# Moving an eviction to ScalarE and re-laying three mixing outputs over two column tiles

## The edit

The two freq outputs of the mixing, of 512 columns each, are computed as two halves of 256 columns on column tiles 2 and 3, both parts beside each other in `ps_mix`, so that one ScalarE operation on 64 partitions squares both, released by a semaphore of its own (`freq_ps`). GpSimd adds the two parts on 64 partitions. The Fourier output moves to tiles 2 and 3 of `ps_c0`, and is evicted in two operations instead of one, as is the root. ScalarE evicts both row pairs of the first convolution; VectorE's eviction and its semaphore `c0_sb` are gone. The squares come ahead of the first convolution's eviction in ScalarE's order.

```diff
-                for evicted in (c0_sb, c0a_sb, sq_sb, fft_sb):
+                for evicted in (c0a_sb, sq_sb, fft_sb):
                     pe.wait_ge(evicted, before(b))
...
+                def mixed(half):
+                    return slice(px.start + half * 2 * N, px.start + (half + 1) * 2 * N)
+
+                def freq(part):
+                    for half in range(2):
+                        last = mm(ps_mix[(2 + half) * G:(3 + half) * G, part * 2 * N:(part + 1) * 2 * N],
+                                  cur_freq[n % 2][0:C + NP, part * G:(part + 1) * G],
+                                  mixin[slot][0:C + NP, 0, mixed(half)], start=True, stop=True)
+                    return last
+
                 conv_tap(0)
-                mm(ps_mix[2 * G:3 * G, :], cur_freq[n % 2][0:C + NP, 0:G], mixin[slot][0:C + NP, 0, px],
-                   start=True, stop=True)
-                mm(ps_mix[3 * G:4 * G, :], cur_fft[n % 2][:, :], mixin[slot][:, 1, px],
-                   start=True, stop=(s > 0))
+                freq(0)
                 conv_tap(1)
+                freq(1).then_inc(freq_ps, 1)
                 conv_tap(2).then_inc(c0_ps, 1)
                 for half in range(2):
-                    part = slice(px.start + half * 2 * N, px.start + (half + 1) * 2 * N)
-                    last = mm(ps_c0[(2 + half) * G:(3 + half) * G, 0:2 * N], cur_freq[n % 2][0:C + NP, G:2 * G],
-                              mixin[slot][0:C + NP, 0, part], start=True, stop=True)
+                    last = mm(ps_c0[(2 + half) * G:(3 + half) * G, 0:2 * N], cur_fft[n % 2][:, :],
+                              mixin[slot][:, 1, mixed(half)], start=True, stop=(s > 0 or half == 1))
...
             def squares(b):
-                act.wait_ge(mix_ps, done(b))
+                act.wait_ge(freq_ps, done(b))
...
-                act.activation(sq[G:2 * G, 0, :], ps_mix[2 * G:3 * G, :], ACT.Square)
-                for half in range(2):
-                    op = act.activation(sq[G:2 * G, 1, half * 2 * N:(half + 1) * 2 * N],
-                                        ps_c0[(2 + half) * G:(3 + half) * G, 0:2 * N], ACT.Square)
-                op.then_inc(sq_sb, 1)
+                act.activation(sq[2 * G:4 * G, :, :], ps_mix[2 * G:4 * G, :].rearrange("p (a b) -> p a b", a=2),
+                               ACT.Square).then_inc(sq_sb, 1)
...
             def fft_strip(n, b, k):
                 act.wait_ge(win_sb, window_free(b))
-                act.activation(dr[2 * G:3 * G, k * ROWS:(k + 1) * ROWS, :], strip(ps_mix[3 * G:4 * G, :]),
-                               ACT.Identity, bias=cur_bf[n % 2][2 * G:3 * G, 0:1]).then_inc(fft_sb, 1)
+                act.wait_ge(mix_ps, done(b))
+                for half in range(2):
+                    row = k * ROWS + 2 * half
+                    op = act.activation(dr[2 * G:3 * G, row:row + 2, :],
+                                        strip(ps_c0[(2 + half) * G:(3 + half) * G, 0:2 * N]),
+                                        ACT.Identity, bias=cur_bf[n % 2][2 * G:3 * G, 0:1])
+                op.then_inc(fft_sb, 1)
...
             def magnitudes(b, k):
                 act.wait_ge(sum_sb, done(b))
-                act.activation(dr[G:2 * G, k * ROWS:(k + 1) * ROWS, :], strip(sq[G:2 * G, 0, :]),
-                               ACT.Sqrt).then_inc(abs_sb, 1)
+                for half in range(2):
+                    row = k * ROWS + 2 * half
+                    op = act.activation(dr[G:2 * G, row:row + 2, :], strip(sq[(2 + half) * G:(3 + half) * G, 0, :]),
+                                        ACT.Sqrt)
+                op.then_inc(abs_sb, 1)
...
-                act.activation(dr[0:G, k * ROWS:(k + 1) * ROWS:2, :], strip(ps_c0[0:G, 0:2 * N]), ACT.Identity,
-                               bias=b0c[0:G, 0:1]).then_inc(c0a_sb, 1)
+                for odd in range(2):
+                    op = act.activation(dr[0:G, k * ROWS + odd:(k + 1) * ROWS:2, :],
+                                        strip(ps_c0[odd * G:(odd + 1) * G, 0:2 * N]), ACT.Identity,
+                                        bias=b0c[0:G, 0:1])
+                op.then_inc(c0a_sb, 1)
...
+                    squares(t)
                     first_rows(t, k)
-                    squares(t)
                     fft_strip(n, t, k)
...
-                pool.tensor_tensor(sq[G:2 * G, 0, :], sq[G:2 * G, 0, :], sq[G:2 * G, 1, :],
+                pool.tensor_tensor(sq[2 * G:4 * G, 0, :], sq[2 * G:4 * G, 0, :], sq[2 * G:4 * G, 1, :],
                                    ALU.add).then_inc(sum_sb, 1)
...
-                    dve.wait_ge(c0_ps, done(t))
-                    dve.wait_ge(win_sb, window_free(t))
-                    ts(dr[0:G, k * ROWS + 1:(k + 1) * ROWS:2, :], strip(ps_c0[G:2 * G, 0:2 * N]),
-                       b0c[G:2 * G, 0:1], None, ALU.add).then_inc(c0_sb, 1)
...
-                dve.wait_ge(c0_sb, done(t))
```

More of the change, by code:

```diff
@@ L232, in build @@
         planes_sb = [carve(5, N) for _ in range(WAYS)]
-        sq = carve(2, PX)
+        sq = carve(2, 2 * N)
         table_load = sb("table_load", [1, 1])
@@ L286, in build @@
         h_ps, h_sb = sem("h_ps"), sem("h_sb")
-        x0_sb, c0_ps, c0_sb = sem("x0_sb"), sem("c0_ps"), sem("c0_sb")
-        mix_ps, sq_sb, sum_sb = sem("mix_ps"), sem("sq_sb"), sem("sum_sb")
+        x0_sb, c0_ps = sem("x0_sb"), sem("c0_ps")
+        mix_ps, freq_ps, sq_sb, sum_sb = (sem(nm) for nm in ("mix_ps", "freq_ps", "sq_sb", "sum_sb"))
         abs_sb, fft_sb = sem("abs_sb"), sem("fft_sb")
@@ L303, in build @@
         credits = [(s, 1) for s in (t_ps, t_sb, ht_ps, ht_sb, y_ps, y_sb,
-                                    h_ps, h_sb, x0_sb, c0_ps, c0_sb, mix_ps, sq_sb, sum_sb, abs_sb,
+                                    h_ps, h_sb, x0_sb, c0_ps, mix_ps, freq_ps, sq_sb, sum_sb, abs_sb,
                                     fft_sb, c0a_sb, dif_sb, low_sb, c2_ps, e_sb, last_sb,
@@ L752, in conv_tap @@
                     return last
+                def mixed(half):
[6 more added lines that the diff above has]
+                    return last
                 conv_tap(0)
-                mm(ps_mix[2 * G:3 * G, :], cur_freq[n % 2][0:C + NP, 0:G], mixin[slot][0:C + NP, 0, px],
-                   start=True, stop=True)
-                mm(ps_mix[3 * G:4 * G, :], cur_fft[n % 2][:, :], mixin[slot][:, 1, px],
-                   start=True, stop=(s > 0))
+                freq(0)
                 conv_tap(1)
+                freq(1).then_inc(freq_ps, 1)
                 conv_tap(2).then_inc(c0_ps, 1)
                 for half in range(2):
-                    part = slice(px.start + half * 2 * N, px.start + (half + 1) * 2 * N)
-                    last = mm(ps_c0[(2 + half) * G:(3 + half) * G, 0:2 * N], cur_freq[n % 2][0:C + NP, G:2 * G],
-                              mixin[slot][0:C + NP, 0, part], start=True, stop=True)
+                    last = mm(ps_c0[(2 + half) * G:(3 + half) * G, 0:2 * N], cur_fft[n % 2][:, :],
+                              mixin[slot][:, 1, mixed(half)], start=True, stop=(s > 0 or half == 1))
                 if s == 0:
-                    last = mm(ps_mix[3 * G:4 * G, 0:N], b1rows[:, :], row0[:, :],
+                    last = mm(ps_c0[2 * G:3 * G, 0:N], b1rows[:, :], row0[:, :],
                               start=False, stop=True)
```

## The program it belongs to

```python
x_0, x_05, x_1 = thirds of the channels (32 each)
x_0 = _group_conv(x_0, conv0_w[None] * Y0[..., None, None], conv0_b, 1)      # 3x3, gated weights
Fre = _frft2d(x_05, ...)
Mix = _group_conv(concat(Fre.real, Fre.imag), conv05_w * Y, conv05_b, 0)     # 1x1
IFRFT = jnp.abs(_frft2d(complex(Mix[:, :C1], Mix[:, C1:]), ...)) / (H * W)
fre = jnp.fft.rfft2(x_1)
mix = _group_conv(concat(fre.real, fre.imag), conv1_w * Y1, conv1_b, 0)      # 1x1
x_1 = jnp.fft.irfft2(complex(mix[:, :C0], mix[:, C0:]), s=(H, W))
out = jnp.concatenate([x_0, IFRFT, x_1], axis=1)
out = conv_general_dilated(out, conv2_w, pad 1) + conv2_b                    # 3x3, 96 to 96
x = x + out
```

## Where the time went without the edit

| | before |
|---|---|
| profiled execution | 3600.22 us |
| its span | 3598.2 us |
| TensorE busy | 3474.1 us, 97% |
| VectorE busy | 2979.8 us, 83% |
| ScalarE busy | 2689.6 us, 75% |
| GpSimd busy | 1388.9 us, 39% |
| DMA, mean | 238 GB/s |

### Profiler output for the unedited kernel

The page is one execution under the profiler, slowest core; times in us unless marked ns, Lnnn a source line. Parts: engine busy times, 40 slices in busy tenths (PEclk is TensorE's granted clock), DMA queues, the critical chain, the costliest instruction groups (busy, mean ns, idle before and its releaser), DMA issues. The chain is left out here.

```text
span 3598.2 us, 121464 instructions
## 1 busy us (share of the span) xinstructions
PE 3474.1 (97%) x44972; PEld 2226.2 (62%) x44972; DVE 2979.8 (83%) x8746; ACT 2689.6 (75%) x5850; POOL 1388.9 (39%) x904
## 2 busy tenths in 40 slices
PE   5899999999999999999999999999999999999877
PEld 3666666666666666666666666666666666666444
DVE  5588888898888989888898888888888898877776
ACT  2688777787877778787787878778787787877664
POOL 1033434334333444334344343434344343344444
PEclk9999999999999999999999999999999999999989
DMA  7899999999898999999999898999989999889654
GB/s 222 238 262 239 254 239 256 241 260 251 231 269 230 252 262 241 253 242 257 234 264 253 234 268 225 258 248 249 260 233 257 236 255 259 212 216 234 168 156 115
DMA packets 797754, 857.58 MB, mean 238 GB/s; under 512 B 63590, under 2 KB 661300, under 8 KB 797172
## 3 DMA queue, kind: packets, MB, share of 16 engines
q1 hardware_dynamic: 797172, 849.82, 89.0%
HBM read 576.81 MB, written 272.76 MB: 236 GB/s over the span
## 5 line engine op out<-in xcount | busy, mean ns | idle before, releaser
L780 PE MATMUL bank<-tb,u 96*32 96x256 f32 x27648 | 1611.2, 382 | 37.3 <-DVE arena L1316 37.0
L1091 POOL TENSOR_TENSOR arena<-arena 32x512 f32<-32x512 f32 x512 | 672.4, 1313 | 2138.3 <-ACT arena L960 2129.2
L780 PEld LDWEIGHTS bank<-tb,u 96*32 96x32 f32 x27648 | 854.6, 110 | 640.1 <-issue 91.2
L750 PE MATMUL bank<-arena,cur_w 128*32 128x256 f32 x6144 | 761.1, 382 | 31.5 <-ACT arena L950 14.1
L995 ACT ACTIVATE dr<-bank,b0c 32x256 f32<-32x256 f32 x512 | 237.0, 463 | 643.6 <-PE bank L750 638.9
L1334 DVE SCALAR_TENSOR_TENSOR arena<-dr 96x256 f32<-96x256 f32 x513 | 442.1, 862 | 285.4 <-ACT dr L977 280.5
L750 PEld LDWEIGHTS bank<-arena,cur_w 128*32 128x32 f32 x6144 | 361.4, 110 | 321.6 <-issue 37.1
L725 PE MATMUL bank<-gmat,tsb 128*128 128x256 f32 x2048 | 528.4, 381 | 4.8 <-ACT arena L986 4.3
L757 PE MATMUL bank<-arena,cur_fft 128*32 128x512 f32 x1024 | 532.2, 601 | 0.0
L755 PE MATMUL bank<-arena,cur_freq 101*32 101x512 f32 x1024 | 532.1, 601 | 0.0
L1063 POOL TENSOR_TENSOR arena<-arena 128x1024 f32<-128x1024 f32 (+1 forms) x193 | 457.9, 2373 | 15.1
(11 more groups left out here) (153 smaller groups left out, 5506.3 us busy)
## 6 DMA issues: line engine op xcount, KB each, us to landing
planes<-arena SPq DMA_DIRECT2D x512, 320.0 KB, 4.3
arena<-planes SPq DMA_DIRECT2D x256, 384.0 KB
stat_raw<-in_x SPq DMA_DIRECT2D x182, 512.0 KB, 5.6
arena<-in_x SPq DMA_DIRECT2D x704, 128.0 KB, 4.6
arena<-in_x SPq DMA_DIRECT2D x176, 384.0 KB, 4.9
out<-arena SPq DMA_DIRECT2D x176, 384.0 KB, 4.2
arena<-in_x SPq DMA_DIRECT2D x256, 256.0 KB, 4.9
arena<-planes SPq DMA_DIRECT2D x256, 256.0 KB
```

The lines of the kernel that those rows point to most:

```text
L750: last = mm(ps_c0[odd * G:(odd + 1) * G, 0:2 * N], cur_w0[n % 2][:, dw, odd, :], here[:, :, dw:dw + N], start=(dw == 0), stop=(dw == 2))
L780: last = mm(bank[j * G:(j + 1) * G, w * 2 * N:(w + 1) * 2 * N], u2[:, m, dw, third * G:(third + 1) * G], tb[:, g % 2, m, 2 * quarter:2 * q ...
L1091: pool.tensor_tensor(sq[G:2 * G, 0, :], sq[G:2 * G, 0, :], sq[G:2 * G, 1, :], ALU.add).then_inc(sum_sb, 1)
```

## Expected

TensorE was taken to bound almost the whole run, idling only in the last 36 strips; about 25 us gained there (36 x 0.7) and 2 us at the start gave 3573 us, range 3553 to 3592.

## Timing with the edit

The edit hardly moved the run time (+0.3%).

The changed kernel takes 3610.01 us (median of 20 runs) against 3599.84 us before (median of 20): a ratio of 1.003 with a 95% interval of 1.0022 to 1.0038. It is 10 us slower, where 3573 us were forecast.

The account below looks back on a forecast made before the run.

Parts of the forecast that it names:

- Some 476 of the 512 strips were to show no difference: Strips before the last 36: TensorE's columns unchanged, added matmuls run beside others; no difference, 0.01 us per strip would be 5 us.
- The strongest way to the other side: ScalarE becomes every strip's serial resource, delaying transforms' operands: 0.05 us in each of 476 strips, 3610 us; slower over 0.2%: 0.07.
- The last strips were to gain some 25 us: Last 36 strips, where no further image is transformed: 36 x 0.7, about 25 us.
- 5.9 and 5.2: Length in us of one late strip: about 5.9 before the change, 5.2 expected after it.
- the sum held fixed: Late-strip estimate: TensorE's own work, at most 4.65 us per strip, was the floor; 5.2 expected between it and 5.9.
- The gain was to come from taking the odd rows' eviction off VectorE: Late strips: eviction waits behind the previous strip's windows; ScalarE does it behind the squares, cutting the loop; VectorE loses 0.47 us.
- one wait of 3.51 us: TensorE idle in one late strip; first convolution began 0.32 us after the odd rows' eviction, read as the wait's cause.
- ScalarE was to come out nearly even: ScalarE per strip: pays 463 ns for eviction and some 150 ns per split operation, saves 2 x 369 ns of squares.
- The start was to gain 2 us: Start of the run, eight strips without output products: 2 us more gain.

## Looking back

### Why the prediction was wrong

The main cause of the 10 us: a gain of 40.9 us in the last strips was eaten by 46.0 us in the middle, where TensorE now waits in strip 28 of each of the first 14 images for VectorE (1.59 us in the eighth; an image has 32 strips), and then, in 13 of the 14, runs at a granted clock of 0.50 for some 3 us. The first eight strips lose another 3.5 us and the end of the run 1.3. With GpSimd's output addition held back in that one strip, and nothing else altered, the kernel took 3570.6 us: the middle fell by 40.3 us. That shows the wait as the cause.

What TensorE waits for is the fold, with which VectorE frees a PSUM bank behind the windows of the strip before (the planes that it forms for the last convolution). The fold comes late when GpSimd's long addition (2.4 to 2.5 us) meets those windows, and for this the addition must be early and the windows late. The new layout, with the squares first, lets the addition start about 2 us earlier against TensorE, so that it meets the windows and stretches one operation from 0.41 to 2.58 us. With the old order of squares and evictions, and all else as changed, the addition comes behind the fold and the kernel took 3566.6 us. The moved eviction makes ScalarE's list longer; two strips ahead, where ScalarE also has its table loads behind it (1.28 us each), its root comes late, VectorE waits 1.17 us for it and begins the next windows 0.76 us later than with the odd rows' eviction put back on VectorE. In that last kernel, which took 3558.2 us, strips 28 and 29 took 12.84 us on average; 13 of the 14 images had no wait, and the one that had it had late windows too. With the eviction moved and the old layout the windows were later still, but the addition began behind the fold, and the two strips took 12.72, as before, and with the whole change 16.07. What part the table loads have in the lateness was read from the timeline and not tried. The Trainium skill's page "SBUF — State Buffer" (section "Who interferes with whom") says that a VectorE instruction with two SBUF inputs contends with a GpSimd instruction that reads SBUF; its section "SBUF: two separate sides" adds that whichever comes second blocks until the first is through. This trace agrees: the stretched operation, with two SBUF inputs, took up to 2595 ns and ended 0.3 us behind the addition, and the two operations of that fold, with one input from PSUM, stayed within 406 to 425 ns in all their 241 runs between 700 and 2900 us.

Point by point:

- Some 476 of the 512 strips were to show no difference. This is the step that failed. I looked for work that TensorE gains and for serial time on ScalarE, saw TensorE without idle time, and took the slack behind it as safe. It was not sized: in strip 28 of the kernel before, the fold ended about 1.2 us before TensorE wanted the bank, and the change spent 3.0 us (0.25 us later windows, 0.5 and 2.2 us of stretched operations). The two added matmuls per strip were no error: the other strips differ by 0.005 us.
- The strongest way to the other side was ScalarE's evictions, 0.05 us in each strip, 3610 us. That the time was met is luck: the loss is in two strips of 32. With the eviction moved alone, ScalarE's longer list did cost time, but in one strip of 32 (0.55 us in strip 25, 7.6 us in all); that kernel took 3609.4 us, with a gain of only 12.1 us at the end.
- The last strips were to gain some 25 us. They gained 40.9: a strip took 6.37 us before (222.8 / 35) and 5.20 after, where I had put 5.9 and 5.2. The length before was mis-sized. Some 14.5 of the 40.9 us are matmul time, which the sum held fixed: the granted clock of these strips rose from 0.90 to 0.97.
- The gain was to come from taking the odd rows' eviction off VectorE. This is wrong in the main. Moved alone it brought 12.1 us; the layout without it brought 45.0, with VectorE's eviction in its old place. I had read the path from one wait of 3.51 us in front of the first convolution; there were four of that kind in these strips, 14.1 us together, and 13 waits for the fold, 33.9 us. Both the fold and the eviction stand behind a chain of squares, sum, root and windows, and their lateness was that of the chain. The new layout shortens it: from the convolution's start to the root's end it is 4.18 us, with the eviction on VectorE, instead of 5.94. Which of the two, squares or sum, does more was not separated; their order in ScalarE's list does little (183.7 us with the old order for 181.9 in the late strips).
- ScalarE was to come out nearly even. It gained 0.29 us per strip. The split root and Fourier evictions cost 197 and 251 ns (2 x 414 less 631, 2 x 465 less 680) where some 150 were put; and no engine's mean says what the root's lateness costs in the one strip where it matters.
- The start was to gain 2 us. It lost 3.5: without output products a strip there takes 5.11 us in the changed kernel from the third on (the first two 5.99 and 6.35), and 4.3 to 6.0 before. Every kernel with the eviction on ScalarE has 43.0 to 43.3 us in the first eight strips, the new layout with it on VectorE 41.4, the kernel before 39.5.

### What to carry to other kernels

An engine that bounds the run without any idle time is fed through slack, and a change that moves only other engines must be held against that slack at its thinnest place, here one strip in 32, where several once-per-image jobs stand in VectorE's list. Making an engine off the path faster also moves the start of its next operation: look at what that one will run beside, and whether the two hinder each other. And a change of two parts is best timed in its parts: here one alone was worth 1.2% and the other cost 0.2%, and together they cost 0.3%.

### What the runs showed of the hardware that was not expected

A single gap of 1.59 us in TensorE's work, with it busy since the same place one image earlier, was followed by matmuls at a granted clock of 0.50 (1.2 GHz) until about 1868 us. Strip 29, which has no wait of its own, took 1.64 us longer for it, so that the clock cost nearly as much again as the wait. This came behind 13 of 14 such gaps; behind the fourteenth, of 1.62 us, the clock stayed at 1.00, and the two strips lost 1.84 us instead of 3.5. What decides between the two is not shown.

And GpSimd's operation gave up little in the encounter: its addition took 2.49 us beside the stretched operation, against a mean of 2.37 us over all, while VectorE's took six times its usual time.
